# Keys laid out by tile column for a folded table, fewer key loads, another read order on ScalarE, two gathers a step

### What does this kernel compute?

```python
B, S, D = x.shape; H = 16; hd = D // H                       # 8, 1024, 256
r = jnp.arange(S)
rel = jnp.clip(r[:, None] - r[None, :], -64, 64) + 64
q, k, v = (proj(Wq), proj(Wk), proj(Wv))
a_q, a_k, a_v = Eq[rel], Ek[rel], Ev[rel]
logits = (q k^T + einsum('bhld,lmd->bhlm', q, a_k) + einsum('bhmd,lmd->bhlm', k, a_q)
          + einsum('lmd,lmd->lm', a_q, a_k)) / hd ** 0.5
attn = softmax(logits)
out = attn v + einsum('bhlm,lmd->bhld', attn, a_v)
# experts, per 1024 tokens: softmax router, top 2, capacity 128
h = gelu(einsum('gech,ehf->gecf', expert_in, wi)); expert_out = einsum('gecf,efh->gech', h, wo)
y = x + out + einsum('gech,gtec->gth', expert_out, combine)
```

### What was edited?

Six things. (1) The keys are stored with their padding (`KW` columns, head inside row) and loaded with one DMA for each part and half, six in all in place of twelve; the table of slots is turned so that a part's copies lie side by side. (2) VectorE and ScalarE each copy two quarters of the keys into `keys_x`, where a column index runs over tiles in neighbouring elements, and `fold_chunk` reads it. (3) The subtractions of the queries' and side rows' parts in the preamble move from GpSimd to VectorE, `parts_k` comes before the split of the table, and the stores are ordered anew. (4) The first two heads' tables (before: three) are made in the preamble, the rest two a step in the first eight steps. (5) In a step ScalarE reads the near bank (`tpy`) before it takes the exponential `prob`. (6) Two gathers a step, two sums a step, in place of one and four; the second half of the queries is projected in step 0.

```diff
-Q_SLOTS = (0, 0, 0, 1, 1, 2)
-K_SLOTS = (0, 1, 2, 0, 1, 0)
+Q_SLOTS = (0, 1, 2, 0, 1, 0)
+K_SLOTS = (0, 0, 0, 1, 1, 2)
...
-QL_FIRST = 3
+QL_FIRST = 2
...
+GATHERS = 2
 GATHER = MOE_END + 4
-SUMS = 4
-SUM = GATHER + TOPK * NT + 2
+SUMS = 2
+SUM = GATHER + TOPK * NT // GATHERS + 2
...
+        keys_x, = over(0, ("keys_x", [KX, H, P, KT], BF16))
...
+        def by_column(copy, hd):
+            return copy(keys_x[:, hd:hd + GH].rearrange("k h c t -> k h t c"), keys[0:KX, hd:hd + GH].rearrange("k h (t c) -> k h t c", c=P))
...
                     sp.wait_ge(k_out[u][part], 16)
-                    for slot in range(SLOTS):
-                        if K_SLOTS[slot] == part:
-                            sp.dma_start(keys[slot * HD:(slot + 1) * HD, 2 * GH * u:2 * GH * (u + 1), PAD:],
-                                         opnd_k[part, u * P:(u + 1) * P].rearrange("(h e) n -> e h n", e=HD)).then_inc(k_in, 16)
+                    slot, n = RUNS[part]
+                    src = bass.AP(opnd_k.tensor, (part * D + u * P) * KW, [[0, n], [2 * GH * KW, HD], [1, 2 * GH * KW]])
+                    sp.dma_start(keys[slot * HD:(slot + n) * HD, 2 * GH * u:2 * GH * (u + 1)].rearrange("k h n -> k (h n)"), src).then_inc(k_in[u], 16)
...
-                    both = keys[0:K_LEFT].rearrange("k h (t c) -> k h t c", c=P)
...
                             last = t_.matmul(to[:, a * STEPS:(a + 1) * STEPS], tabk[:, side, (2 - side) * P - c:(3 - side) * P - c],
-                                             both[:, :, side:side + NT, c], start=side == 0, stop=side == 1)
+                                             keys_x[:, :, c, side:side + NT], start=side == 0, stop=side == 1)
...
# ScalarE
+                for u in range(2):
+                    act.wait_ge(k_in[u], 16 * PARTS)
+                    act.wait_ge(rows_set, 1)
+                    by_column(a.copy, 2 * GH * u + GH).then_inc(keys_act, 1)
...
+                    if 0 <= k < STEPS:
+                        act.wait_ge(tpy_done, k + 1)
+                        a.activation(places(NEAR, NT // 2), tpy[:, NEAR * P:], ACT.Exp, scale=-1.0)
+                        a.copy(places(0, NEAR), tpy[:, 0:NEAR * P]).then_inc(tpy_read, 1)
                     if n < STEPS:
                         ge(act, tpy_done, n - NR + 1)
                         ge(act, win_out[n // 2 % (NR // 2)], 32 * (n // NR))
                         act.wait_ge(max_ready, n + 1)
                         a.activation(prob[:, n % NR], bank(near_bank(n))[:, 0:WIN], ACT.Exp,
                                      bias=nmax[:, n % NM:n % NM + 1], scale=-1.0).then_inc(prob_ready, 1)
-                    if 0 <= k < STEPS:
-                        act.wait_ge(tpy_done, k + 1)
-                        a.activation(places(NEAR, NT // 2), tpy[:, NEAR * P:], ACT.Exp, scale=-1.0)
-                        a.copy(places(0, NEAR), tpy[:, 0:NEAR * P]).then_inc(tpy_read, 1)
...
# GpSimd
-                pool.wait_ge(s_hi, 1)
-                p.tensor_tensor(srest[:], sproj[:], spart[0][:], ALU.subtract).then_inc(s_rest, 1)
-                rest_q(0)
-                pool.wait_ge(s_mid, 1)
-                p.tensor_tensor(spart[2][:], srest[:], spart[1][:], ALU.subtract).then_inc(s_lo, 1)
-                low_q(0)
...
-                    if GATHER <= n < GATHER + TOPK * NT:
-                        k, t = divmod(n - GATHER, NT)
-                        if n == GATHER:
+                    for m in range(GATHERS * (n - GATHER), GATHERS * (n - GATHER + 1)):
+                        if not 0 <= m < TOPK * NT:
+                            continue
+                        k, t = divmod(m, NT)
+                        if m == 0:
...
# VectorE
-                dve.wait_ge(xn_ready, 2)
-                split(tk[:], marks[:, 0:3], tabk[:].rearrange("k c n -> k (c n)"), kparts).then_inc(tabs_ready, 1)
                 for u in range(2):
                     parts_k(u)
+                split(tk[:], marks[:, 0:3], tabk[:].rearrange("k c n -> k (c n)"), kparts).then_inc(tabs_ready, 1)
+                dve.wait_ge(s_hi, 1)
+                v.tensor_tensor(srest[:], sproj[:], spart[0][:], ALU.subtract).then_inc(s_rest, 1)
+                dve.wait_ge(q_hi, 1)
+                v.tensor_tensor(qrest0[:], qproj0[:], qpart0[0][:], ALU.subtract).then_inc(q_rest, 1)
...
+                for u in range(2):
+                    dve.wait_ge(k_in[u], 16 * PARTS)
+                    dve.wait_ge(rows_set, 1)
+                    by_column(v.tensor_copy, 2 * GH * u).then_inc(keys_dve, 1)
```

More of the change, by code:

```diff
@@ L65 @@
 END = STEPS + LOUT - 2
-QL_FIRST = 3
+QL_FIRST = 2
 QL_PER_CHUNK = 3
-QL_CHUNKS = QL_FIRST * NT // QL_PER_CHUNK
-QL_FROM = 1
+QL_CHUNKS = -(-QL_FIRST * NT // QL_PER_CHUNK)
+QL_TWO = 2
+KT = KW // P
 RQ_C = 4
@@ L176, in aux_use, with ql_tiles @@
     return int(quad_at(n, LROWS) is not None or quad_at(n, LNEAR) is not None or moe_slice(n) is not None)
-def ql_tile(n):
-    i = QL_FIRST * NT + n - QL_FROM
-    return divmod(i, NT) if n >= QL_FROM and i < STEPS else None
+def ql_tiles(n):
+    first = QL_FIRST * NT + QL_TWO * min(n, NT) + max(0, n - NT)
+    return [divmod(i, NT) for i in range(first, min(STEPS, first + (QL_TWO if n < NT else 1)))]
 def ql_count(hd):
@@ L190, in ql_count @@
         return -(-NT * (hd + 1) // QL_PER_CHUNK)
-    return QL_CHUNKS + NT * (hd + 1 - QL_FIRST)
+    steps = NT // QL_TWO * (hd + 1 - QL_FIRST)
+    return QL_CHUNKS + (steps if steps <= NT else NT + NT * (hd + 1 - QL_FIRST - QL_TWO))
 def skew_store_step(hd):
-    return NT * hd - 14
+    return NT // QL_TWO if hd == QL_FIRST else NT * hd - 14
 def skew_load_step(hd):
@@ L242, in build @@
         eb = lambda n, s, d=F32: early.enter_context(nc.sbuf_tensor(n, s, d))
-        kproj, krest = [eb(f"kproj{u}", [P, SW]) for u in range(2)], [eb(f"krest{u}", [P, SW]) for u in range(2)]
-        kpart = [[eb(f"k{n}{u}", [P, SW], BF16) for n in ("hi", "mid", "lo")] for u in range(2)]
+        kproj, krest = [eb(f"kproj{u}", [P, KW]) for u in range(2)], eb("krest", [P, KW])
+        kpart = [[eb(f"k{n}{u}", [P, KW], BF16) for n in ("hi", "mid", "lo")] for u in range(2)]
         qproj0, qrest0 = eb("qproj0", [P, S]), eb("qrest0", [P, S])
@@ L280, in build @@
         tri = sb("tri", [P, 2 * P], BF16)
[L283 to L293, removed]
@@ L294, in build @@
-        vb, = over(NP * S * 4, ("vb", [P, H, VT, VW], F32))
+        KX_BYTES = H * KW * 2
+        xt, wprod, upper, tk, qp0, qp1, qp2, qp3, qp4, tabq_first = over(
+            KX_BYTES // 2, ("xt", [P, NT, D], F32), ("wprod", [P, DH, D], F32), ("upper", [P, 2 * P], F32), ("tk", [KX, 2 * NU], F32),
+            *((f"qp{n}", [KR, NXT], BF16) for n in range(3)), *((f"qp{n}", [KR, NXT], F32) for n in (3, 4)),
+            ("tabq_first", [GH * HD, QL_FIRST, NXT], F32))
+        kp0, kp1, kp2, kp3, kp4 = over(
+            KX_BYTES // 2, *((f"kp{n}", [KX, 2 * NU], BF16) for n in range(3)), *((f"kp{n}", [KX, 2 * NU], F32) for n in (3, 4)))
@@ new lines, in build @@
+        xnT, wq, wv, wr, stats, mv, std, rstd, wd, wk = over(
+            KX_BYTES, ("xnT", [P, DH, S], F32), ("wq", [P, DH, D], F32), ("wv", [P, DH, D], F32),
+            ("wr", [P, DH, E], F32), ("stats", [P, NT, 6], F32), ("mv", [P, NT, 2], F32),
+            ("std", [P, NT], F32), ("rstd", [P, NT], F32), ("wd", [P, DH, SIDE], F32), ("wk", [P, DH, D], F32))
+        lsub, lexp, prob_e, same, cand, left, ranked = over(
+            KX_BYTES + 8192 + 2 * 2048 + 928, *((n, [P, NT, E], F32) for n in ("lsub", "lexp", "prob_e", "same", "cand", "left")),
+            ("ranked", [P, TOPK, NT, E], F32))
@@ L295, in build @@
+        keys_x, = over(0, ("keys_x", [KX, H, P, KT], BF16))
+        qproj1, qrest1, *qpart1 = over(0, ("qproj1", [P, S], F32), ("qrest1", [P, S], F32), *((f"q{n}1", [P, S], BF16) for n in ("hi", "mid", "lo")))
+        vb, = over(NP // 2 * S * 4, ("vb", [P, H, VT, VW], F32))
         probT = sb("probT", [P, NP, NT, P])
@@ L329, in build @@
         k_out = [[sem(f"k_out{u}{p}") for p in range(PARTS)] for u in range(2)]
-        k_in, w_row_in, q_in = sem("k_in"), sem("w_row_in"), sem("q_in")
+        k_in = [sem(f"k_in{u}") for u in range(2)]
+        w_row_in, q_in = sem("w_row_in"), sem("q_in")
         vb_ones, v_done, v_read, vals_out = (sem(n) for n in ("vb_ones", "v_done", "v_read", "vals_out"))
@@ L390, in load_keys, with load_queries @@
                     sp.wait_ge(k_out[u][part], 16)
-                    for slot in range(SLOTS):
-                        if K_SLOTS[slot] == part:
-                            sp.dma_start(keys[slot * HD:(slot + 1) * HD, 2 * GH * u:2 * GH * (u + 1), PAD:],
-                                         opnd_k[part, u * P:(u + 1) * P].rearrange("(h e) n -> e h n", e=HD)).then_inc(k_in, 16)
[L396 to L401, removed]
+                    slot, n = RUNS[part]
+                    src = bass.AP(opnd_k.tensor, (part * D + u * P) * KW, [[0, n], [2 * GH * KW, HD], [1, 2 * GH * KW]])
```

(76 more changed lines are left out.)

64 lines of the change are left out of this document (30 added, 34 removed).

### Where does the old version spend its time?

How to read it: one execution, slowest core, us unless ns; L and a number is a source line. 1 busy time by engine, 2 the same in 40 slices (tenths; PEclk the granted TensorE clock), 3 DMA queues, 4 the chain that set the end, 5 groups by cost and what they waited for, 6 DMA issues and landing times.

```text
span 602.9 us, 14971 instructions; the slowest of 8 cores (591.7 to 602.9 us)
## 1 busy us (share of the span) xinstructions
PE 465.6 (77%) x5446; PEld 352.5 (58%) x5446; DVE 337.8 (56%) x753; ACT 294.8 (49%) x719; POOL 288.7 (48%) x424
## 2 busy tenths in 40 slices
PE   0754569998478788897688989859898997897845
PEld 0424535555256566675576767747776775775633
DVE  3997103124876567565556574626665657566506
ACT  0240002115365566665556665636665667577732
POOL 9150000002558747455554555635565754469821
PEclk9985555558768799799999998979998999899987
DMA  8129992002987474676767667678677754664782
GB/s 231 52 75 157 157 296 44 0 1 79 165 207 217 129 204 142 178 203 168 216 174 210 172 180 226 161 195 230 168 204 197 208 162 132 190 199 130 85 89 80
DMA packets 127107, 95.16 MB, mean 158 GB/s; under 512 B 7505, under 2 KB 115940, under 8 KB 127029
## 3 DMA queue, kind: packets, MB, share of 16 engines
q1 hardware_dynamic: 125499, 91.06, 57.2%
q0 software_dynamic: 1536, 3.15, 4.3%
HBM read 51.46 MB, written 43.76 MB: 158 GB/s over the span
## 4 chain that ended last, share of the span: by engine, by line
PE 42%; DVE 14%; issue 10%; DMA 9%; ACT 8%; POOL 8%; SPq 5%; DVEq 2%; POOLq 0%; ACTq 0%
PE po L672 6%; PE aux L711 5%; PE aux L719 5%; PE lg L623 5%; PE tpy L647 4%; PE lg L604 4%; PE tpx L633 3%; POOL spread L1100 3%; DVE least L1322 2%; DMA spread<-eout,row_from 2%; POOL bandu L1022 2%; DMA opnd_k<-kmid 2%; ACT probT L948 2%; ACT probT L964 2%; SPq L386 2%
## 5 line engine op out<-in xcount | busy, mean ns | idle before, releaser
L1022 POOL TENSOR_TENSOR bandu<-fold,consts 128x256 f32<-128x256 f32 x128 | 101.9, 800 | 153.9 <-DVE nmax L1336 106.5
L1336 DVE CUSTOM_DVE_ANT_0 lg<-lg,bandu,least 128x512 f32<-128x512 f32 x128 | 97.1, 759 | 25.9 <-DVE least L1322 15.9
L1110 DVE SCALAR_TENSOR_TENSOR tlin<-consts,pk 128x128 f32<-128x128 f32 x116 | 40.0, 351 | 123.3 <-PE pk L595 121.1
L948 ACT ACTIVATE probT<-tpx 128x512 f32<-128x512 f32 x128 | 77.3, 604 | 64.3 <-PE tpx L633 56.6
L623 PE MATMUL lg<-keys,qa 96*128 96x128 bf16 (+7 forms) x464 | 98.5, 298 | 7.8 <-DVE least L1322 5.9
L1322 DVE TENSOR_REDUCE least<-lg 128x1 f32<-128x512 f32 x128 | 87.5, 683 | 12.8 <-PE lg L623 12.6
L960 ACT ACTIVATE prob<-lg,nmax 128x256 f32<-128x256 f32 x128 | 60.7, 474 | 60.9 <-DVE nmax L1336 54.0
L647 PE MATMUL tpy<-consts,prob 128*128 128x128 f32 x256 | 58.0, 311 | 40.4 <-ACT probT L965 40.1
L672 PE MATMUL po<-probT,vals 128*18 128x128 f32 x2048 | 70.1, 279 | 0.9 <-DMA vals<-vals_d 0.9
L647 PEld LDWEIGHTS tpy<-consts,prob 128*128 128x128 f32 x256 | 27.1, 148 | 62.9 <-ACT prob L960 42.4
L633 PE MATMUL tpx<-qa,keys 99*128 99x128 bf16 (+1 forms) x512 | 52.0, 226 | 12.8 <-DVE acc L1314 11.5
(11 more groups left out here) (201 smaller groups left out, 764.5 us busy)
## 6 DMA issues: line engine op xcount, KB each, us to landing
skew<-tlin SPq DMA_DIRECT2D x32, 512.0 KB, 5.6
prow<-prob SPq DMA_DIRECT2D x96, 128.0 KB, 3.2
fq<-skew SPq DMA_DIRECT2D x16, 512.0 KB, 5.7
near<-prow SPq DMA_DIRECT2D x64, 128.0 KB, 3.2
wi<-in_wi SPq DMA_DIRECT2D x16, 512.0 KB, 6.0
xn<-in_wo SPq DMA_DIRECT2D x16, 512.0 KB, 6.6
keys<-opnd_k SPq DMA_DIRECT2D x12, 272.0 KB, 12.5
prow<-prob SPq DMA_DIRECT2D x32, 96.0 KB, 4.1
```

What stands on the lines that cost most here:

```text
L948: a.activation(places(NT // 2, NT), tpx[:], ACT.Exp, scale=-1.0).then_inc(tpx_read, 1)
L1022: p.tensor_tensor(bandu[:, n % NF, 0:WIN].rearrange("p (a c) -> p a c", a=2), fold[:, hd, t].rearrange("p (a c) -> p a c", a=1).to_broadca ...
L1336: v.tensor_tensor_reduce(yb, yb, bandu[:, n % NF], 1.0, found, ALU.add, ALU.min, accum_out=nmax[:, n % NM:n % NM + 1]).then_inc(max_ready, 1)
```

### How fast was the old version?

| what | value |
|---|---|
| median of three runs | 606.45 us |
| profiled execution, its own time | 604.69 us |
| profiled execution, span of the slowest core | 602.9 us |
| spans of the eight cores | 591.7 to 602.9 us |
| TensorE busy | 465.6 us (77%) |
| VectorE, ScalarE, GpSimd busy | 337.8, 294.8, 288.7 us |
| DMA packets, bytes | 127,107, 95.16 MB |

### What did the forecast say?

Three stages with different limits: a fold starved by sparse reads, TensorE's wait for ScalarE in the steps, the last gather's landing at the end. 606.5 - 20 - 14 - 2 = 570.5 us; predicted 571, range 548 to 598.

### What happened to the run time?

The edit cost 3.8% of the run time.

The changed kernel takes 632.3 us (median of four runs), the kernel before 607.15 us beside it: ratio 1.038 with a 95% interval of 1.029 to 1.048. It is slower by about 23 us by the ratio (3.8% of 606). The ratio leaves out runs in which the cores of one half of the chip had a lower clock, while the median of four includes one of them (649.04 us; the other three took 627.95 to 635.39 us). The profiled execution took 635.39 us, with a span of 633.6 us on its slowest core (core 4); the eight spans are 618.2 to 633.6 us.

A forecast was written before the change was run, and what follows sets the result against it.

The forecast's parts named there:

- Dense reads speed the fold up and let the clock rise: Fold before the steps: sparse reads starve the array; dense ones cut 55 us to about 27, counted as 18 us gain.
- The copies by column, at most 6.8 us behind the last key load: Before the fold: reordering 4,608 elements a piece, at ScalarE's 378 ns for 256, costs at most 6.8 us.
- Fewer and larger key loads: Before the fold: key loads go from twelve to six and one skew store leaves the queue, 8 us gained.
- The part ahead of the steps, -20 us: Everything before the steps: fold gain, copies' cost and cheaper key loads together give about -20 us.
- ScalarE reads the near tiles' bank before its exponential: In the steps: TensorE waits 33.2 us for this read; moved ahead of the exponential, half stays won, -14 us.
- Two gathers a step at the end, -2 us: At the end: the last gather's 12.19 us landing wait is put among working steps, -2 us.
- VectorE stalls earlier: At the end: a cost set against the gathers' gain, given no size of its own within the -2 us.
- The strongest way to the other side: Whole kernel: fold stays 55 us whatever the stride, copies add 6.8, about 608 us; within 2% 0.12, slower 0.04.

### Why was the prediction wrong?

The prediction was 571 us, in a range of 548 to 598; 632.3 us were measured, 3.8% above the kernel before (interval 2.9 to 4.8%) in place of 6% below. The main cause is the key loads, whose cheapness (8 us of gain) is the step of the prediction that failed most. They were meant to be cheaper because there are six in place of twelve; in fact the larger ones have the number of copies (3 or 2) as their outermost dimension and ran on about as many DMA engines; those of one copy spread over all 16. From 50 to 60 us the DMA share was 0.19 of 16 engines, and the last keys landed at 98.0 us; the fold before had begun at 72.2 us. With each load issued as one load for each copy, the same bytes and rows, the share was 1.04, the fold began at 97.0 us in place of 118.8, step 0 came at 118.8 in place of 141.0, and the kernel took 605.4 us, ratio 0.999 to the kernel before: that one thing is the size of the whole loss.

It is not the whole miss. With the loads split the part ahead of the steps is 17.9 us faster than before, close to the 20 forecast, and the losses in the first steps and at the end, told below, use that up.

The Trainium skill, page "DMA: Bandwidth & Descriptors", section "Why a DMA increments its semaphore by 16 and not by 1", says that the number of engines is the largest up to 16 that divides the slowest dimension, not counting those of size 1, of both access patterns, and that for loads like these they are the lowest-numbered ones. By that rule the loads of three, two and one copies run on 3, 2 and 16 engines and share the first, which carries 16 + 16 + 1 rows a half. The trace agrees: on the semaphore of the first half 13 landings are counted from 43.2 to 44.3 us, right behind the load of one copy, and the last eight, three of them its own by that rule, come from 51.5 to 72.6 us. Its section "Rules for kernel authors" names a leading zero-stride dimension of c copies as the case to avoid.

Point by point:

- **Dense reads speed the fold up and let the clock rise: right, but its size came from a misread row.** The forecast was 107 ns a matmul at the higher clock, 27 us for 256 and some more at the lower one, and 18 us of gain. The row that gave 107 ns, four dense matmuls at 202.76 us of the kernel before, lies in a stretch with a granted clock of 0.50 (1.2 GHz) and not at the higher one:

```profile
202.00:203.00 1.00, 1.00 (x9) 0.80 (x8) 0.62 (x2) 0.79 (x3) 0.84 (x2) 0.50 0.00 0
```

So 107 ns is what dense reads give at the lower clock, half of the fold's 217 ns at the same clock. In the changed kernel, with runs of eight neighbours, the fold took just these 107 ns at 0.50 and 68 ns once the clock had risen: 19 us for 256 matmuls in place of 61 (the 61 include 5.6 us of waiting for a store), a gain of 42 us where 18 were counted. With the stride put back and the copies left out the fold took 61 us, the clock stayed at 0.50, and the kernel took 651.1 us. The Trainium skill, page "Advanced Engine Details and Errata", section "Memory Cachelines", says that SBUF has lines of 16 bytes and that at least two hits in a line are needed for full speed; one bf16 in 256 bytes gives one hit a line, and the halved rate at an unchanged clock agrees.

- **The copies by column, at most 6.8 us behind the last key load: this term of the sum was mis-sized threefold.** It took 20.3 us on ScalarE, 4.4 ns an element (10.2 us on VectorE). The bound had been taken from ScalarE's 378 ns for 256 fp32 elements read from PSUM and written side by side, a row with neither stride in it. Walked in the order of the output the copy took 9.7 us, and the kernel 620.9 us.
- **Fewer and larger key loads, 8 us of gain together with one store less on the queue: wrong in sign**, and the step that failed most, as above: the fold began 46.6 us later than before, and 21.8 of them went with the loads' spread alone. The row read for it, 11.92 us of waiting for a store of keys, told of a queue that was full on all 16 engines (DMA share over 1 in that stretch), not of the number of loads.
- **The part ahead of the steps, -20 us: measured +4.4 us** (step 0 at 141.0 in place of 136.6): 42 us won in the fold's own span (61.3 to 19.3) were paid with a start 46.6 us later.
- **ScalarE reads the near tiles' bank before its exponential, half of a 33.2 us wait of TensorE stays won, -14 us: not there.** Steps 16 to 113 took 332.9 us before and 332.5 after. The wait did halve (33.2 to 16.5 us), but the wait was not worth its length in time: with the old order put back the stretch took 337.3 us and the kernel 634.9. The order is worth 5 us by these two traces, up to 10 against other runs of the new order, and 2.6 us of the kernel's time, within the noise. Part of the wait came back under another name, and something not identified costs the changed kernel a few us in these steps.
- **Two gathers a step at the end, -2 us: measured +11.8 us.** From the first gather to the first sum took 52.3 us with one gather a step and 47.7 with two: the gathers, 16 in some 50 us, were limited by their landing, not by their issue. VectorE works in order, and its wait of 16.4 us for them now fell with four steps of scores still to come, where before it fell behind the last; from the first sum to the end took 32.4 us in place of 16.1. The prediction had named this (VectorE stalls earlier) and priced it at almost nothing. With one gather and four sums a step put back it was 16.6, and the kernel took 618.2 us.
- **Not foreseen: a wait in the first steps, +11.2 us.** The change lays the second half of the queries' parts over the first buffers of `probT` in place of the later ones, so ScalarE waits for their stores at step 6 and no longer at step 10, and 15.4 us of that wait were spent behind the store of the values, issued just ahead. With the queries' store issued first the kernel took 621.6 us: 6 us of the loss were gone in the first 16 steps, the rest moved to the values.

The strongest way to the other side, as it was put, was that the fold stays slow whatever the stride, which gave 608 us. That mechanism was wrong too, and 632.3 us lie beyond its time for the reasons above. What stays open: how the losses add up when several are undone together, which was not tried; what the moved subtractions and the two tables in place of three in the preamble are worth, which were not undone by themselves; and what limits the copy that reads with a stride.

### What carries over to other kernels?

Before merging DMAs, look at what becomes the outermost dimension: a broadcast of 3 or 2 copies there left a load on three or two engines of 16, and splitting the loads was worth 24 to 27 us (605.4 in place of 632.3; 3.9% of 606 by the ratios). Size a layout copy by a row with the same strides and element size: here it was 4.4 ns an element in place of the 1.5 taken from a dense row. And a wait of an in-order engine for data that arrive at their own pace belongs at the end of the work, not as early as the issue allows. Before a row is taken as the price of something at the higher clock, read the granted clock of its own stretch.

### What did the runs show of the hardware?

- TensorE reading its moving operand one bf16 in 256 bytes ran at half the rate of runs of eight (217 against 107 ns for 128 columns) at the same granted clock of 0.50; the profile shows it as 100% busy in both cases, and with the stride the clock did not rise in 61 us, while with dense reads it was at a mean of 0.81 from 8 us after the start on.
- A bf16 copy in SBUF, 99 partitions x 4,608 elements: 20.3 us on ScalarE and 10.3 us on VectorE with neighbouring reads and writes 18 bytes apart; 9.7 and 5.9 us with reads 256 bytes apart and neighbouring writes. VectorE was the faster one both times.
- Sixteen indirect gathers of 128 rows of 1 KB took 44 to 52 us from the first issue to the first sum, as means over the cores, in every kernel, whether issued in 31 or in 40 us.
- The order of dimensions alone spread or bunched a load: rows of 18,432 bytes with a leading dimension of three or two copies went 2 to 3 at a time (DMA share 0.19, 65 GB/s), the same rows with 16 partitions leading 12 at a time (1.04, 173 GB/s).
